# Scattered rows of 256 bytes instead of 200 in a two-layer graph network

## The diff under test

A row of `binned` has 128 bf16 (256 bytes) instead of 100 (200 bytes). The three parts stay at columns 0 to 98, the node's low digit moves from column 99 to column 127 (it is addressed as `PW - 1`), and columns 99 to 126 are not used. Everything that is as wide as a row becomes wider with it: each scattered row, the zeros that are written (a row of 32 slots has 8,192 bytes instead of 6,400), and each row that is read back, as well as the buffers. VectorE writes zeros to the new columns of `load_b` once, before the loop.

```diff
@@ -14,7 +14,7 @@
 CT = 4
 CH = TILES // CT
 BC = 2 * CH
-PW = PARTS * FW + 1
+PW = 128
 SLOTS = 512
 SK = SLOTS // P
 HALF_ROWS = 32
@@ -781,6 +781,7 @@
                 dve.sem_inc(where_ready, AHEAD)
                 dve.sem_inc(msg_ready, AHEAD)
                 dve.sem_inc(left_made, 2)
+                then(dve, nc.vector.memset(load_b[:, :, :, PARTS * FW:PW], 0.0))
                 then(dve, nc.vector.tensor_scalar(iota_1[:], iota_row[:, 0:RM], 1.0, None, ALU.add))
                 R = dve.value_load(rounds[0:1, 0:1], min_val=1, max_val=RM)
                 LINKS = 2 * 5
```

## The program it belongs to

```python
edge_index = jnp.stack([src, dst])
h = jnp.maximum(_layernorm(x), 0.0)
# layer 0: row, col = src, dst
diff = h[col] - h[row]
x = x + segment_sum(edge_weight[:, None] * diff, row, num_segments=12500)
h = jnp.maximum(_layernorm(x), 0.0)
# layer 1: tpw = MLP(edge_attr_8), four 8x8 matrices per edge
hs_e, hv_e = h[src][:, :8], h[src][:, 8:].reshape(-1, 8, 3)
m0 = ALPHA * (einsum('eu,euw->ew', hs_e * sh0, W00)
              + einsum('eui,ei,euw->ew', hv_e, sh1, W110) / sqrt(3))
m1 = ALPHA * (einsum('eu,ei,euw->ewi', hs_e, sh1, W01)
              + einsum('eui,euw->ewi', hv_e * sh0, W10))
x = x + h_self + segment_sum(concat(m0, m1), dst) / sqrt(16)
```

## Where the time went without the edit

| | |
|---|---|
| time, median of 3 runs | 8737.13 us |
| the profiled execution: time, span | 8734.63 us, 8732.8 us |
| stages in the span | prepare 0 to 142 us, layer 0 to about 4335, fold to about 4600, layer 1 to the end |
| TensorE busy | 6488.0 us (74%) |
| VectorE busy | 5855.0 us (67%) |
| ScalarE busy | 4877.5 us (56%) |
| GpSimd busy | 6278.0 us (72%) |
| DMA | 791.18 MB, mean 91 GB/s |
| mean granted TensorE clock | 0.773 of full speed |

### One profiled run, no edit

How to read it: one execution, slowest core, us unless ns; L and a number is a source line. 1 busy time by engine, 2 the same in 40 slices (tenths; PEclk the granted TensorE clock), 3 DMA queues, 4 the chain that set the end, 5 groups by cost and what they waited for, 6 DMA issues and landing times. The chain is left out here.

```text
span 8732.8 us, 182944 instructions
## 1 busy us (share of the span) xinstructions
PE 6488.0 (74%) x46408; PEld 4529.9 (52%) x46408; DVE 5855.0 (67%) x21317; ACT 4877.5 (56%) x20807; POOL 6278.0 (72%) x6493
## 2 busy tenths in 40 slices
PE   3666666677677677677657888888888888888887
PEld 2333333334344444444445666666666666666666
DVE  6444444456667667677666777777777777777777
ACT  3666666666666666666403555555555555555555
POOL 3777777777777777777604777777777777777776
PEclk6666666667767767677668888888888888888888
DMA  4333333345555655555462222222222222222222
GB/s 150 108 105 106 101 101 106 101 127 146 156 147 148 178 154 144 144 155 141 120 148 54 44 44 44 44 44 43 42 44 44 44 44 44 44 44 43 42 44 47
DMA packets 990210, 791.18 MB, mean 91 GB/s; under 512 B 615705, under 2 KB 889226, under 8 KB 982966
## 3 DMA queue, kind: packets, MB, share of 16 engines
q1 hardware_dynamic: 580528, 502.87, 22.5%
q0 software_dynamic: 209152, 149.21, 7.7%
q10 hardware_dynamic: 200442, 138.01, 5.3%
HBM read 460.04 MB, written 331.50 MB: 91 GB/s over the span
## 5 line engine op out<-in xcount | busy, mean ns | idle before, releaser
L1182 POOL DMA_INDIRECT hs<-h_tab,idx_sb x3232 | 3065.1, 948 | 1313.4 <-issue 929.7
L879 POOL DMA_INDIRECT binned<-load_b,where x3232 | 3182.1, 985 | 1028.8 <-issue 948.9
L1226 PE MATMUL paths_ps<-w_sb,hid_sb 65*128 65x256 f32 x6472 | 1772.1, 422 | 608.4 <-DVE parts L1316 594.0
L1236 PE MATMUL acc_ps<-parts,onehot 128*128 128x248 f32 x6464 | 1799.8, 431 | 66.0 <-DVE parts L1316 65.6
L1226 PEld LDWEIGHTS paths_ps<-w_sb,hid_sb 65*128 65x128 f32 x6472 | 1302.6, 208 | 1009.7 <-DVE parts L1316 814.4
L1197 ACT ACTIVATE scaled<-hs,sh_sb 128x32 f32<-128x32 f32 x3232 | 773.5, 310 | 1817.5 <-DMA hs<-h_tab,idx_sb 1771.7
L1236 PEld LDWEIGHTS acc_ps<-parts,onehot 128*128 128x128 f32 x6464 | 1445.2, 224 | 314.5 <-DVE parts L1316 94.6
L633 PEld LDWEIGHTS rank_ps<-in_bin,ones_b 128*128 128x128 bf16 x2424 | 237.5, 115 | 1830.7 <-DVE in_bin L833 1294.2
L633 PE MATMUL rank_ps<-in_bin,ones_b 128*128 128x294 bf16 (+2 forms) x2424 | 446.7, 307 | 958.8 <-DVE in_bin L833 958.5
L1299 DVE TENSOR_TENSOR prod<-paths_ps,scaled 128x256 f32<-128x256 f32 x2424 | 878.6, 418 | 317.1 <-ACT scaled L1197 316.5
L1204 ACT ACTIVATE dist<-iota_row,delta 128x128 f32<-128x128 f32 x3232 | 1020.1, 386 | 0.0
(11 more groups left out here) (181 smaller groups left out, 9053.9 us busy)
## 6 DMA issues: line engine op xcount, KB each, us to landing
hid_sb<-hidden SPq DMA_DIRECT2D x406, 256.0 KB
dig_sb<-digits SPq DMA_DIRECT2D x202, 512.0 KB
hidden<-hid ACTq DMA_DIRECT2D x202, 512.0 KB
feed<-binned SPq DMA_DIRECT2D x94, 800.0 KB
binned<-load_b,where POOLq DMA_INDIRECT x3232
hs<-h_tab,idx_sb POOLq DMA_INDIRECT x3232, 2.3
binned<-zeros SPq DMA_DIRECT2D x41, 800.0 KB
binned<-zeros SPq DMA_DIRECT2D x27, 1075.0 KB
```

Of the source, the lines that this page charges most:

```text
L879: pool.indirect_dma_start(binned, bass.IndirectOffsetOnAxis(ap=where[:, c, t:t + 1], axis=0), load_b[:, c, t, :], None).then_inc(sent[c], 16)
L1182: pool.indirect_dma_start(hs[:, s, t, :], None, h2_tab, bass.IndirectOffsetOnAxis(ap=idx_sb[:, s, t:t + 1], axis=0)).then_inc(got[c], 16)
L1226: last = nc.tensor.matmul(paths_ps[:, c % 2, t, :], hid_sb[:, s, e:e + P], w3_sb[:], start=True, stop=True)
L1236: last = nc.tensor.matmul(acc_ps[:, s, 0:RC], onehot[:, c % 2, t, :], parts[:, c % 2, t, :], start=(q == 0 and t == 0), stop=(q == CH - 1 ...
```

## A guess before measuring

Where the change acts, GpSimd was taken to set the pace, with two short stretches waiting for DMA. 9 (clears) + 13 (readback) + 3 (scatter) = +25 us, 8762 us; predicted 8760 us, range 8728 to 8790.

## On the chip

New time over old: 1.0016, so close to no change.

| | before | after |
|---|---|---|
| time, median of 18 runs each | 8736.95 us | 8752.59 us |
| ratio | | 1.0016, 95% interval 1.0009 to 1.0022 |
| profiled execution, span | 8732.8 us | 8751.4 us |
| DMA | 791.18 MB | 880.52 MB |

The account below looks back on a forecast made before the run.

Parts of the forecast that it names:

- the clears: Before the scatter, every engine idles while 16 DMAs write zeros; 3.7 MB more at 397 GB/s was to add 9 us.
- the readback: After the scatter, 51 blocks are read back; 0.5 to 1.3 us more landing was to add 9 to 22 us, say 13.
- the scatter itself: Scatter stage, 3,232 indirect DMAs on GpSimd: longer instructions under more traffic were to add only 3 us.
- the likeliest of the three cases: Whole kernel slower by over 0.2%, chance 0.55; within was given 0.34 and faster by over 0.2% 0.11.
- the strongest rival: Scatter stage: 256-byte rows write cheaper, 985 ns falls towards 948, at most 120 us back; a small part held possible.
- the loop is bound by buffers and not by throughput: Readback: three buffers share a 9.0 us loop, 3.0 us a block, so landing sets the pace.
- nothing on GpSimd's path waits for this traffic: Scatter stage: 28% more traffic meets DMA engines about half idle, so wider rows should leave the stage alone.

## Looking back

### Why the prediction was nearly right, and which of its terms were not

The prediction was 8760 us, from a sum of +25 us (8762): 9 for the clears, the DMAs that write zeros to the table `binned` before the scatter, 13 for the readback of the table's last part behind the scatter, and 3 for the scatter itself, GpSimd's 3,232 indirect DMAs of 128 rows. Measured were +15.6 us, 8 to 19 by the interval. The range, 8728 to 8790, held it; the likeliest of the three cases, slower by over 0.2%, didn't come, since 0.16% is less. Part of this is luck. The scatter stage became about 8 us shorter instead of 3 longer, and layer 1, which stood in the sum as nothing, took 3 to 9 us more; the two misses take back much of each other.

**The main cause is two short stretches that wait for DMA bytes.** Ahead of the scatter every engine waits for 16 clears. With the wider rows they write 16.8 instead of 13.1 MB, and the first scatter starts 9.1 us later, at 173.8 instead of 164.7 us. The kernel before with only 3.7 MB of further zeros at this place started it at 174.9 us and took 8 to 10 us longer (ratio 1.0011, interval 1.0002 to 1.002). Behind the scatter, 51 blocks are read back through three buffers. A load of 512 KB lands after 5.4 us, one of 400 KB after 4.8 us; three buffers share the 0.6 us, 51 x 0.6 / 3 = 10.2 us, and the stretch grew by 10.1 us, from 164.2 to 174.3. Widening only these reads in the kernel before made the stretch 177.5 us, with a ratio of the whole time (1.0008, 0.9999 to 1.0018) that can't show it by itself. A second execution of either kind, with the reads of the kernel before and of the kernel after, took 168.3 and 173.6 us, so the growth lies between 5 and 10 us.

**The clears were forecast right**, +9 us from 3.7 MB at the 397 GB/s that the saturated queues showed.

**The readback was forecast right in kind and a little too dear**, 13 us. The term came from an estimate of 0.5 to 1.3 us more landing, of which about 0.8 makes 13 us; 0.6 was measured. By the DMA view a packet of the queue that reads took 53.6 ns before (0.586 x 16 x 145 us / 25,344) and 59.5 ns after, a mean 11% higher for 28% more bytes in most of them; the median packet of the readback went from 38 to 46 ns, 21%. That the loop is bound by buffers and not by throughput was right as well: with five buffers instead of three the stretch took 141.2 us, VectorE never waited again for a load after the first block, and the whole kernel took 0.3% less than the one before (ratio 0.997, 0.9961 to 0.9979).

**The step that failed is the +3 us for the scatter stage.** The prediction added it for longer instructions of GpSimd under more traffic, and gave no source for the size. The sign was wrong. Three executions with rows of 256 bytes took 4156.6, 4161.8 and 4165.9 us for this stage, mean 4161.4; three with rows of 200 took 4166.3, 4170.5 and 4172.6, mean 4169.8. The groups lie only just apart, but the difference of 8.4 us is that of the time by which GpSimd's instructions exceed 957 ns each, 79.0 instead of 87.0 us in all (means of the same six), while the waits in which GpSimd ran dry are 6.6 us in both groups. It is clearest up to 1850 us, where nothing is read back yet: with rows of 256 bytes a scatter instruction took 977 ns there in two executions and 978 in the third, with rows of 200 it took 982, 984 and 984. The prediction had named the way, rows on 256-byte boundaries being cheaper, as the strongest rival; it gave 8 us net, and not the 120 us that it would at most have given.

That the width alone doesn't do it is shown by rows on either side of 256. Rows of 248 bytes, with 3% fewer bytes, took 1.0035 of the kernel before, and rows of 264 bytes 1.0045; the rows of 256 between them 1.0016 and, beside the 264 on one chip, 1.0012. The two unaligned kernels spent 4189.3 and 4188.0 us in the scatter stage, 27 us more than the mean of the aligned ones: 12 us in longer instructions and 15 in longer gaps between them. That nothing on GpSimd's path waits for this traffic, as the prediction had it, was so with rows of 256 bytes and not with these: GpSimd ran dry for 23 us instead of 6.6. The typical reading packet is no dearer for it, with medians of 45 ns for 992 bytes, 47 for 1,056 and 46 for the 1,024 between; the slow ones are, so that the means are 60.6, 62.7 and 54.2 to 56.1 ns. In the scatter's own writes the median shows it too: 88 ns for 1,984 bytes and 94 for 2,112, against 84 for 2,048. The Trainium skill, page "DMA: Bandwidth & Descriptors", section "How a descriptor splits into AXI transactions", says that a descriptor on a 256-byte boundary is cut into whole transactions of 256 bytes and a leftover, and one that starts elsewhere begins its first transaction at the boundary below and fetches bytes that it doesn't use. The means of the reading packets agree with it in direction, 60.6 ns for 992 bytes off the boundary against 54.2 for 1,024 on it, and their medians, 45 and 46 ns, don't show it; no run here shows the transactions themselves.

As an estimate, wider rows off the boundary cost 19 us in the scatter stage (4188.7 us on average, against 4169.8 us with 200 bytes), the boundary gives 27 us of that stage back, and what is left of the bill are the clears, the readback and layer 1.

**What stays open.** The means of the executions give 9.0 (first scatter) - 8.4 + 7.7 (readback: 173.95 - 166.25 us, without the five buffers and the widened one) + 5.0 (layer 1) = 13.3 us, within the 8 to 19 us measured. Layer 1, which no line of the change touches, took 4072.0, 4071.9 and 4072.2 us in the kernels with the old rows and 4074.8 to 4080.8 us in the five with wide ones: 3 to 9 us more. In the kernel after, 7.9 of its 8.8 us are in the gather's own instructions, 951 instead of 948 ns each. Which of the moved tables or buffers causes that wasn't tried.

The boundary need not be one of 256 bytes. 200, 248 and 264 are multiples of 8 and of no higher power of two, so the runs can't tell 256 from 16, 32, 64 or 128; a row of 272 or 320 bytes would, and wasn't run. The rows move in the buffers on the chip as well as in the table, and the runs don't separate the two. Up to 1850 us the readback can have no part in the shorter instructions; whether the scatter's own writes or the clears make them shorter is open, as both moved to the boundary together.

### What to carry to other kernels

Padding a row costs where an engine waits for bytes in bulk, so look first for the stretches in which every engine stands idle beside saturated queues, or in which a small ring of buffers waits for landings; there the bytes are to be counted, and with the wide rows here more buffers gave more (33 us) than the wider rows had cost there (5 to 10 us). If a row in memory has to grow, measure it on a round boundary and not only at the least width: here 256 bytes was faster than both 248 and 264, though none of them was faster than the 200 of before. A stage in which GpSimd issues back to back still has a margin that other queues' traffic eats into, 77 to 92 us of 4.17 ms here, and it moves with the alignment of the rows.

### What was not expected of the hardware

- Alignment shows in the slow packets more than in the typical one. Reads of 992 and 1,056 bytes off the 256-byte boundary have medians of 45 and 47 ns, 1,024 bytes on it 46 ns, but 95% of them are below 135, 138 and 59 ns. Loads of 4,096 bytes beside them, which the change leaves alone, took 232.7 and 239.0 ns on average beside unaligned rows and 196.7 beside aligned ones. The hardware queue that carries the reads and clears was busy 32.9% of the stage with 377.80 MB and rows of 248 bytes, and 29.2% with 385.85 MB and rows of 256.
- GpSimd's indirect DMA of 128 rows took 958 ns (median) with rows of 200 bytes and 959 ns with 248, 256 and 264.
- Five loads in flight instead of three raised the readback from 187 to 229 to 242 GB/s and the DMA engines' busy share from 0.78 to 0.98, while a single load landed after 6.0 us instead of 5.4.
